# Next-image loads issued from ScalarE's queue, and a bias product over 128 rows, in a float32 attention-and-convolution kernel

### Which function is being tuned?

```
x = L0(x)        # (4, 256, 64, 64): softmax attention over the 4096 pixels of an image, q and k with 32 channels, plus x
x1, x2 = x[:, :128], x[:, 128:]
q_l, k_l, v_l = (conv2d(x1, w, b, pad=1) * BNS for (w, b) in ((wq, bq), (wk, bk), (wv, bv)))   # 3x3, 64x64 pixels
q_h = spectral_transform(x2, ...) * BNS
k_h, v_h = conv2d(x2, wk2, bk2, stride=2, pad=1) * BNS, conv2d(x2, wv2, bv2, stride=2, pad=1) * BNS
attn = concatenate([upsample2x_align(channel_attn(q_h, k_h, v_h)), channel_attn(q_l, k_l, v_l)], axis=1)
out = conv2d(attn, w_out, b_out)   # 1x1, output (4, 256, 64, 64)
```

### Which lines change?

SyncE only stores. ScalarE issues the next image's loads: chunks 0 and 1 after its evacuations s = 0 and 2 of quarter 1, chunks 2 and 3 after those of quarter 3, and chunks 4 to 7 behind its last evacuation, ahead of the first projection of the next image. The waits for the load before of the same parity are kept and now stand in ScalarE's program. The bias product takes all 128 rows instead of rows 0 to 63. `NCH` is 8, `B` is 4.

```diff
@@ sync
             for b in range(B - 1):
                 load_d(b)
                 store(b, 0)
-                sp.wait_ge(up_l, b * 4 + 2)
-                apart(sp)
-                load(b + 1, 0, (0,))
-                store(b, 1)
-                load(b + 1, 0, (1,))
-                store(b, 2)
-                store(b, 3)
                 for c2 in range(1, NCH // 2):
-                    load(b + 1, c2)
+                    store(b, c2)
@@ tensor
                     if m == 1:
-                        pe.matmul(o, sel[0:64, :], bias_qk[0:64, :], start=True, stop=False)
+                        pe.matmul(o, sel[:, :], bias_qk[:, :], start=True, stop=False)
@@ scalar
+            def next_image(b, c2, s):
+
+                act.wait_ge(up_l, b * 4 + (2 if c2 == 0 else 4))
+                act.wait_ge(x_in[s], (b + 1) * (16 * NCH // 2) + c2 * 16 + 16)
+                px = slice(c2 * (2 * CHUNK) + s * CHUNK, c2 * (2 * CHUNK) + (s + 1) * CHUNK)
+                act.dma_start(img[:, :, px], x[(b + 1) * CT:(b + 2) * CT, :, px].rearrange("c p n -> p c n")).then_inc(x_in[s], 16)
...
                         if s == 0 and q < 3:
                             up_high(q + 1)
+                        if b + 1 < B and s % 2 == 0 and q in (1, 3):
+                            next_image(b, q // 2, s // 2)
+                if b + 1 < B:
+                    for c2 in range(2, NCH // 2):
+                        for s in range(2):
+                            next_image(b, c2, s)
```

### What does the profiler show before the change?

One profiled execution on the slowest core, in us unless ns is written; L12 is line 12 of the kernel. 1 busy time (PEld: TensorE's weight loads), 2 busy tenths in 40 slices (PEclk: granted clock), 3 DMA queues, 4 the chain that ended last, 5 costly groups with the idle time before them and its releaser, 6 DMA issues.

```text
span 2894.8 us, 56335 instructions
## 1 busy us (share of the span) xinstructions
PE 2841.5 (98%) x20372; PEld 2651.9 (92%) x20372; DVE 2093.7 (72%) x3578; ACT 1551.3 (54%) x2779; POOL 538.9 (19%) x738
## 2 busy tenths in 40 slices
PE   7999999999899999999989999999998999999999
PEld 6999999998799999999879999999987999999997
DVE  7777777687777777768777777776877777776676
ACT  5555555534555555553465555555345555555534
POOL 3354002360200000236020000023502000011350
PEclk9999999999999999999999999999999999999999
DMA  2200000101200000010120000001011000000101
GB/s 84 78 8 8 0 0 0 57 1 37 80 1 0 0 0 0 0 56 1 40 77 1 0 0 0 0 0 56 1 61 57 1 0 0 0 0 0 56 1 59
DMA packets 22741, 59.64 MB, mean 21 GB/s; under 512 B 1890, under 2 KB 4196, under 8 KB 21348
## 3 DMA queue, kind: packets, MB, share of 16 engines
q1 hardware_dynamic: 22628, 58.14, 5.8%
HBM read 37.36 MB, written 20.77 MB: 20 GB/s over the span
## 4 chain that ended last, share of the span: by engine, by line
PE 90%; DVE 6%; issue 2%; ACT 2%; DMA 0%; DVEq 0%; ACTq 0%; SPq 0%; POOL 0%; POOLq 0%
PE ps L428 17%; PE ps L430 17%; PE ps L429 17%; PE ps L352 8%; PE ps L359 7%; PE ps L340 7%; PE ps L342 6%; PE ps L341 6%; DVE mx L1002 1%; PE ps L470 1%; ACT qk L744 1%; PE ps L346 1%; DVE vlo L972 1%; PE ps L414 1%; PE ps L365 1%
## 5 line engine op out<-in xcount | busy, mean ns | idle before, releaser
L972 DVE TENSOR_TENSOR ring<-ps,ring 128x512 fp32r<-128x512 f32 x1084 | 740.0, 683 | 585.0 <-ACT ps L824 568.2
L428 PE MATMUL ps<-vhi,ring 128*128 128x258 f32 x4096 | 1160.5, 283 | 0.3
L430 PE MATMUL ps<-vhi,ring 128*128 128x258 f32 x4096 | 1157.3, 283 | 0.0
L429 PE MATMUL ps<-vlo,ring 128*128 128x256 f32 x4096 | 1153.0, 281 | 0.0
L823 ACT ACTIVATE ring<-ps 128x512 fp32r<-128x512 f32 x1024 | 613.7, 599 | 842.4 <-PE ps L352 842.4
L429 PEld LDWEIGHTS ps<-vlo,ring 128*128 128x128 f32 x4096 | 775.7, 189 | 45.0
L428 PEld LDWEIGHTS ps<-vhi,ring 128*128 128x128 f32 x4096 | 777.0, 190 | 35.9 <-DVE stage L1070 6.1
L430 PEld LDWEIGHTS ps<-vhi,ring 128*128 128x128 f32 x4096 | 776.4, 190 | 0.0
L824 ACT ACTIVATE ps<-ps 128x512 f32<-128x512 f32 x1024 | 607.3, 593 | 0.0
L996 DVE TENSOR_REDUCE mx<-ps 128x1 f32<-128x512 f32 x896 | 591.6, 681 | 0.8 <-PE ps L359 0.8
L352 PE MATMUL ps<-qk 128*128 (+1 forms) x1024 | 414.0, 405 | 8.3 <-DVE ring L972 5.9
(11 more groups left out here) (232 smaller groups left out, 3914.0 us busy)
## 6 DMA issues: line engine op xcount, KB each, us to landing
image<-x SPq DMA_DIRECT2D x32, 512.0 KB, 4.5
out<-stage SPq DMA_DIRECT2D x64, 256.0 KB, 2.2
vhi<-d_store SPq DMA_DIRECT2D x4, 1952.0 KB, 7.5
vlo<-d_store SPq DMA_DIRECT2D x4, 1952.0 KB, 12.7
stage<-weights SPq DMA_DIRECT2D x4, 488.0 KB, 3.5
d_store<-whi SPq DMA_DIRECT2D x1, 1952.0 KB, 6.1
d_store<-wlo SPq DMA_DIRECT2D x1, 1952.0 KB, 12.4
stage<-weights SPq DMA_DIRECT2D x6, 288.0 KB, 3.0
```

Of the source, the lines that this page charges most:

```text
L428: pe.matmul(ps[:, qt, 0:VC], hi, vhi_t[:, t, :], start=(t == 0), stop=False)
L429: pe.matmul(ps[:, qt, 0:C], hi, vlo_t[:, t, :], start=False, stop=False)
L430: last = pe.matmul(ps[:, qt, 0:VC], lo, vhi_t[:, t, :], start=False, stop=(t == NT - 1))
L972: return dve.tensor_tensor(o, a, f(b_), ALU.subtract)
```

### What were the times without the change?

| what | value |
|---|---|
| time, median of 3 (lowest to highest) | 2896.76 us (2893.91 to 2897.35) |
| profiled execution, time | 2896.53 us |
| profiled execution, span | 2894.8 us |
| PE busy | 2841.5 us (98%) |
| DVE busy | 2093.7 us (72%) |
| ACT busy | 1551.3 us (54%) |
| POOL busy | 538.9 us (19%) |
| granted TensorE clock, mean | 0.992 of full speed |
| chain that ended last | PE 90%, DVE 6%, issue 2%, ACT 2%, DMA 0% |
| loads of `image` | 32 issues of 512 KB, median 4.5 us from issue to landing |

### What happened to the run time?

The kernel now needs 0.55% more time.

The changed kernel took 2911.97 us (median of 5 runs, 2910.22 to 2913.17), the kernel before 2896.32 us (median of 5, 2893.91 to 2897.35). The ratio is 1.0055, with a 95% interval of 1.0041 to 1.0069: 15.7 us slower. The profiled execution took 2913.17 us with a span of 2911.4 us.

A forecast was written before the change was run, and what follows sets the result against it. The prediction took TensorE (98% busy) to bound the kernel. It summed 25 us of delay at three image changes + 4 us of lower clock - 10 us from the bias product = 19 us slower: 2916 us, range 2904 to 2926.

The forecast's parts named there:

- ScalarE's hold: At each image change, load waits in ScalarE's program start its first projection evacuation 9.4 us later, from two 5 us rounds.
- What is got back: At image changes, ScalarE's old wait for chunk 2 is deducted from its delay: 2.41, 0.38 and about 0.5 us.
- The clock's price on top: After about 9 us idle at image changes, a lower granted clock slows TensorE's matmuls, adding 4 us in all.
- The bias product: On TensorE, using 128 rows instead of 64 saves 0.30 us, 32 times: 10 us.
- The way to the other side: Quick landings hold ScalarE only 3 us per image change, giving about 2893 us; faster by over 0.2% had 5%.

### Why was the prediction right on the direction and the size, and which terms were off?

**The main cause.** The change made the kernel slower, by 15.7 us (ratio 1.0055, 1.0041 to 1.0069), because ScalarE works in program order and the last four loads of each next image, with their waits for earlier landings, were put ahead of the evacuations that the next image's projections need. ScalarE idled 11.0, 9.3 and 10.0 us there, and TensorE then 10.9, 9.0 and 9.8 us. With only those four loads per image given back to SyncE the kernel took 2880.8 us instead of 2912.0. With them left on ScalarE but placed behind its work on the first two chunks of the next image it took 2891.1 us. The move of the loads alone cost 24.1 us, and the bias product over all 128 rows gave 9.3 us back.

**ScalarE's hold.** The prediction said that the evacuation of the next image's q and k would start 9.4 us later, out of two rounds of about 5 us in which each load waits for the one two before it. Measured from the first projection matmul, it had started at 1.58 us in each change and now starts at 12.26, 10.45 and 11.17 us: 10.7, 8.9 and 9.6 us later, 9.7 on average. The sum of the hold was right; its parts were not. The load of chunk 3, beside the stores, took 8.2, 6.3 and 6.7 us to land at the three changes and the load two behind it, issued only then, 3.7, 4.0 and 4.3 us, not 5 and 5. That the two errors nearly cancel is luck. The Trainium skill, page "DMA: Bandwidth & Descriptors", section "Rules for kernel authors", has a rule for overlapping a transfer with work: issue a DMA early, compute, and wait on its semaphore late. The runs agree: with the waits for landings later in ScalarE's program the kernel took 20.9 us less.

**What is got back, a term that was too small.** Of the hold, 28 us over three changes, the prediction deducted only what ScalarE itself had waited for chunk 2 before (2.4, 0.4 and an assumed 0.5 us), and took the other 25 us to be on the path. The hold also took the place of waits that TensorE had had before. Before the change it was idle 3.4, 1.4 and 1.6 us ahead of and behind the v products of the next image's second chunk (chunk 1), waiting for ScalarE and VectorE; after it, its idle time ahead of these products is 10.9, 9.0 and 9.8 us and the old waits are all but gone. So TensorE's idle time grew by 7.4, 7.6 and 8.2 us, 23.2 together.

**The clock's price on top, a term that was too large.** The prediction added 4 us for matmuls at a lower clock after the idle time. The lower clock did come: behind the idle time of the first change the granted clock was 0.51 for 6.0 us, and the v products of chunk 1 started every 0.21 us instead of every 0.12. They took 6.0, 5.1 and 5.1 us at the three changes instead of 3.6 each, 5.4 us more. But at the first and the third change the kernel before had run its next matmuls, up to chunk 3, partly at half pace after its own idle time, and the changed kernel runs them at full pace: 6.3, 6.3 and 6.2 us instead of 7.5, 6.4 and 7.7, 2.7 us less. Net that is 2.7 us, not 4. With the 23.2 us of idle time it makes up the 25.9 us by which the changes grew, where the prediction had 29. The loads alone measured 24.1 us in time; the trace of that kernel shows the changes 25.5 us longer and the rest of the span 2.5 us shorter, and why the rest got shorter is open.

**The bias product.** The prediction put 0.30 us on each of the 32 products over 64 rows, 10 us. In the traces the stretch of three matmuls around one went from 0.74 to 0.36 us, which is 0.38 for each and would be 12.2 us; the kernel gained 9.3 us with the bias product alone. The prediction left out the gap ahead of the product (0.20 instead of 0.12 us), and assumed that every product's gain reaches the end; the two pull opposite ways, so its 10 us came out closer than its working. From the first bias product of an image to the first projection of the next the kernel became 2.2 us shorter (171.45 to 169.25 us in the first image), not the 3.0 of eight such products. What takes up the rest is open. The Trainium skill, page "TensorEngine Tiling (Array Packing)", section "Key Properties", says that changing the tiling mode drains TensorE. The trace fits, with a gap on both sides of the 64-row product that is gone at 128 rows; no run here shows that the mode is the reason.

**The way to the other side.** The prediction named quick landings, with ScalarE held only 3 us a change, as the way to 2893 us. ScalarE's queue did not make landings quicker: the median of the 24 loads from it was 4.7 us, against 4.5 us for all 32 before. The Trainium skill says as much on the page "DMA: Bandwidth & Descriptors", section "Issuing engines are not separate DMA queues": a second issuing engine saves only the time to issue.

### What carries over to other kernels?

A DMA issue is cheap on a compute engine (0.4 us here), but its wait is not: before you move a transfer to an engine that computes, add up the waits for landings that move with it, and look at what stands behind them in that engine's program. The part of a move that has no wait to bring along can be worth it while the rest is ruinous: four early loads per image on ScalarE and four late ones on SyncE gave 5.6 us over the bias product alone, while all eight on ScalarE lost 25.6 us against it, and still 4.7 us with the last four placed later. When two independent edits come in one change, time each alone; here one hid 9 us of the other's cost. And before an idle time is put into the sum, look at which idle time of the bottleneck engine it replaces.

### What did the runs show of the hardware?

- A bias product over 64 rows between products over 128 rows made the stretch of three starts around it 0.74 us instead of 0.36. Products over 96 rows in the same kernel do not show it: at the first image change of the kernel before, the matmuls around one start at 737.74, 737.86 (the 96-row product, 512 columns) and 738.09 us, its own 0.23 us and nothing on either side.
- A TensorE idle of 9 to 11 us was followed by matmuls at half pace: after 10.9 us of it for the next 6.0 us, after 9.0 and 9.8 us of it for the next 3.7 (granted clock 0.51 each time). In the kernel before, an idle of 3.2 us was followed by half pace at once, one of 1.4 us by full pace for 1.9 us and then half pace for 3.2 us, and one of 1.2 us by full pace throughout. With idles of 0.8 to 0.9 us, in the kernel whose last four loads of each image were back on SyncE, the granted clock stayed at 1.00 over all three changes.
- A load of 512 KB took 8.2 us to land in the worst place, beside the last stores and the loads of its neighbours, against a median of 4.7 us and 3.6 at best for the 24 loads of that kernel. In the kernel whose last four loads of each image were back on SyncE the 12 loads that ScalarE issued among the stores had a median of 5.3 us, up to 7.7.
